# Term sums as accumulating transposes, and two normalisations moved to ScalarE, in an attention and mixture-of-experts kernel

### Which function is being tuned?

```python
kv = jnp.einsum('bhil,bhjl->bijhl', k_, v_)
y = irfft(rfft(kv, n=2*L) * rfft(ssm_kernel, n=2*L), n=2*L)[..., :L]
out = y + kv * D[None, None, None, :, None]
out = jnp.einsum('bijhl,bhil->bjhl', out, q_)          # sum over i, q_ = layernorm(x)
x = x + out
x = x + moe_ffn(layernorm(x), gate_w, ...)             # 8 experts, top 2, and a shared expert
```

### Which lines change?

The 28 summing matmuls are marked as transposes (they still accumulate in PSUM). The two normalisations, (x - mean) * rstd on VectorE, become one ScalarE activation each, x * rstd + shift, with shift = -mean * rstd from one more GpSimd operation. ScalarE's order becomes: reverse the context, extend k, (a piece of the weights), normalise q, keep the turned result, normalise x2, extend q.

```diff
@@ gpsimd, rstd_of(which, moments_done, eps_done, rstd_done, shift_done)
                     pool.tensor_tensor(rstd[:, which, u, :], var_eps[:, which, u, :], power[:, :], ALU.pow)\
                         .then_inc(rstd_done, 1)
+                    pool.wait_ge(rstd_done, n)
+                    pass_waits(pool, s)
+
+                    pool.tensor_scalar(shift[:, which, u, :], moments[:, which, u, 0:1], rstd[:, which, u, :], -1.0,
+                                       ALU.mult, ALU.mult).then_inc(shift_done, 1)
@@ tensor, sum_terms
                         mm = pe.matmul(ps_sum[:, lb * P:(lb + 1) * P], halves[:, u, lb, k, :], ident[:, :],
-                                       start=(k == 0), stop=(k == terms - 1))
+                                       start=(k == 0), stop=(k == terms - 1), is_transpose=True)
@@ scalar
+            def norm_q(pair, u):
+                n = no(pair, u)
+                act.wait_ge(q_shift, n)
+
+                act.wait_ge(q_turned, n)
+                act.activation(qn[:, u, :], x_in[:, u, :], ACT.Identity, bias=shift[:, 0, u, :], scale=rstd[:, 0, u, :])\
+                   .then_inc(q_done, 1)
+
+            def norm_x2(pair, u):
+                n = no(pair, u)
+                act.wait_ge(n_shift, n)
+
+                act.wait_ge(xn_turned, n)
+                act.wait_ge(xn_stored[u], 16 * pair + 16)
+                act.activation(xn[:, u, :], x2[:, u, :], ACT.Identity, bias=shift[:, 1, u, :], scale=rstd[:, 1, u, :])\
+                   .then_inc(xn_done, 1)
+
-            run_skewed(act, H, [(0, backwards), (0, extend_k), beside(act, split.high),
-                                (6, keep_turned), (1, extend_q)], peeled=5)
+            run_skewed(act, H, [(0, backwards), (0, extend_k), beside(act, split.high), (1, norm_q),
+                                (6, keep_turned), (5, norm_x2), (1, extend_q)], peeled=5)
@@ vector
-            def norm_q(pair, u):
-                n = no(pair, u)
-                dve.wait_ge(q_rstd, n)
-
-                dve.wait_ge(q_turned, n)
-                dve.tensor_scalar(qn[:, u, :], x_in[:, u, :], moments[:, 0, u, 0:1], rstd[:, 0, u, :],
-                                  ALU.subtract, ALU.mult).then_inc(q_done, 1)
-
-            def norm_x2(pair, u):
-                n = no(pair, u)
-                dve.wait_ge(n_rstd, n)
-
-                dve.wait_ge(xn_turned, n)
-                dve.wait_ge(xn_stored[u], 16 * pair + 16)
-                dve.tensor_scalar(xn[:, u, :], x2[:, u, :], moments[:, 1, u, 0:1], rstd[:, 1, u, :],
-                                  ALU.subtract, ALU.mult).then_inc(xn_done, 1)
-                                (4, add_x), (0, read_x), (4, read_x2), (1, norm_q), (5, norm_x2), (2, weigh((2, 3))),
+                                (4, add_x), (0, read_x), (4, read_x2), (2, weigh((2, 3))),
```

More of the change, by code:

```diff
@@ L381, in attention @@
         stats, moments = sb("stats", [P, 2, 2, 6]), sb("moments", [P, 2, 2, 2])
-        var_eps, rstd = sb("var_eps", [P, 2, 2, 1]), sb("rstd", [P, 2, 2, 1])
+        var_eps, rstd, shift = (sb(n, [P, 2, 2, 1]) for n in ("var_eps", "rstd", "shift"))
         power = sb("power", [P, 1])
@@ L392, in attention @@
         q_stats, q_moments, q_eps, q_rstd, q_done = (sem("q_" + n) for n in ("stats", "moments", "eps", "rstd", "done"))
+        q_shift, n_shift = sem("q_shift"), sem("n_shift")
         n_stats, n_moments, n_eps, n_rstd = (sem("n_" + n) for n in ("stats", "moments", "eps", "rstd"))
@@ L485, in _, with rstd_of @@
             pool.wait_ge(zeroed, 2)
-            def rstd_of(which, moments_done, eps_done, rstd_done):
+            def rstd_of(which, moments_done, eps_done, rstd_done, shift_done):
                 def stage(pair, u):
@@ L520, in _ @@
             run_skewed(pool, H, [beside(pool, split.load), beside(pool, split.reduce),
-                                 (1, rstd_of(0, q_moments, q_eps, q_rstd)),
-                                 (5, rstd_of(1, n_moments, n_eps, n_rstd)), (2, add_halves((0, 1))),
+                                 (1, rstd_of(0, q_moments, q_eps, q_rstd, q_shift)),
+                                 (5, rstd_of(1, n_moments, n_eps, n_rstd, n_shift)), (2, add_halves((0, 1))),
                                  (2, add_halves((2, 3)))], peeled=5)
@@ L623, in _ @@
             act.sem_inc(xnT_done, 2)
+            act.sem_inc(q_done, 2)
+            act.sem_inc(xn_done, 2)
             def backwards(pair, u):
@@ L666, in _ @@
             dve.sem_inc(kv_done, 2)
-            dve.sem_inc(q_done, 2)
             dve.sem_inc(prods_done, LB + 2)
             dve.sem_inc(x2_done, 2)
-            dve.sem_inc(xn_done, 2)
             dve.sem_inc(xT_lo_done, 2)
```

### What does the profiler show before the change?

How to read it: one execution, slowest core, us unless ns; L and a number is a source line. 1 busy time by engine, 2 the same in 40 slices (tenths; PEclk the granted TensorE clock), 3 DMA queues, 4 the chain that set the end, 5 groups by cost and what they waited for, 6 DMA issues and landing times. The chain is left out here.

```text
span 1533.2 us, 30342 instructions
## 1 busy us (share of the span) xinstructions
PE 1358.5 (89%) x8412; PEld 946.7 (62%) x8413; DVE 974.4 (64%) x2140; ACT 495.4 (32%) x956; POOL 490.3 (32%) x533
## 2 busy tenths in 40 slices
PE   2778999999999952898999896999999999997897
PEld 1567788888888842455555553666666666664454
DVE  2677888888888845566776664444444444442688
ACT  1112222222222111244344342444444444443232
POOL 1455656566666620333333331000000000001563
PEclk9899999999999975899999998999999999999999
DMA  4234464646454422465555662222222222222897
GB/s 133 81 108 129 125 179 130 182 128 179 134 177 131 142 88 108 173 196 189 191 191 198 200 200 88 76 82 84 87 83 84 86 82 82 82 82 81 309 335 254
DMA packets 105569, 217.27 MB, mean 142 GB/s; under 512 B 13152, under 2 KB 13152, under 8 KB 105536
## 3 DMA queue, kind: packets, MB, share of 16 engines
q1 hardware_dynamic: 89376, 161.68, 34.0%
q0 software_dynamic: 16160, 55.19, 10.6%
HBM read 122.37 MB, written 94.45 MB: 141 GB/s over the span
## 5 line engine op out<-in xcount | busy, mean ns | idle before, releaser
L575 PE MATMUL a_ps_y<-a_kv,a_toep 128*128 128x288 f32 x1280 | 338.7, 422 | 40.1 <-DVE a_prods L765 37.6
L575 PEld LDWEIGHTS a_ps_y<-a_kv,a_toep 128*128 128x128 f32 x1280 | 247.2, 197 | 109.0 <-issue 37.6
L986 PE MATMUL e_ps_gu<-gu_hi,e_xT 128*128 x1152 | 282.4, 314 | 0.0
L965 POOL DMA_INDIRECT l_g<-y_sorted,slots x64 | 64.3, 1005 | 523.4 <-POOLq L794 484.9
L510 POOL TENSOR_TENSOR a_halves<-a_prods 128x512 f32<-128x512 f32 x128 | 175.4, 1380 | 142.3 <-DVE a_prods L765 142.1
L986 PE MATMUL s_ps_gu<-shared_gu_hi,s_xT 128*128 128x352 f16 x768 | 191.0, 318 | 11.0 <-DMA s_xT<-xT_rows 11.0
L986 PE MATMUL e_ps_gu<-gu_lo,e_xT 128*128 x576 | 180.7, 314 | 0.0
L1093 DVE SCALAR_TENSOR_TENSOR e_hid<-e_ps_gu,scales,e_gated 128x352 f32<-128x352 f32 x72 | 42.0, 584 | 172.3 <-PE e_ps_gu L986 172.3
L986 PEld LDWEIGHTS e_ps_gu<-gu_hi,e_xT 128*128 128x128 f16 x1152 | 113.1, 98 | 52.9 <-issue 0.4
L1022 PE MATMUL e_ps_y<-down_hi,e_hT 128*128 (+1 forms) x432 | 140.3, 379 | 1.0 <-ACT e_hT L1061 1.0
L986 PE MATMUL s_ps_gu<-shared_gu_lo,s_xT 128*128 128x352 f16 x384 | 122.1, 318 | 0.0
(11 more groups left out here) (174 smaller groups left out, 2286.5 us busy)
## 6 DMA issues: line engine op xcount, KB each, us to landing
x_sorted<-a_zero SPq DMA_DIRECT2D x72, 256.0 KB, 4.9
e_x<-x_sorted SPq DMA_DIRECT2D x72, 256.0 KB, 2.6
y_sorted<-e_y SPq DMA_DIRECT2D x72, 256.0 KB, 2.0
a_c_in<-in_ctx SPq DMA_DIRECT2D x32, 256.0 KB, 5.9
a_x_in<-in_x SPq DMA_DIRECT2D x32, 256.0 KB, 5.7
a_toep<-kpad SPq DMA_DIRECT2D x32, 256.0 KB, 5.9
a_x_again<-in_x SPq DMA_DIRECT2D x32, 256.0 KB, 3.5
x_rows<-a_x SPq DMA_DIRECT2D x32, 256.0 KB, 3.1
```

Source lines behind the costliest of these rows:

```text
L575: mm = pe.matmul(out, toep[:, u, t], kv[:, u, r, :].rearrange("p b n -> p (b n)"), start=(ib == 0), stop=(ib == lb))
L965: pool.indirect_dma_start(out=g[:, m % SL, k, :], out_offset=None, in_=y_dram[:, :], in_offset=bass.IndirectOffsetOnAxis(ap=slots[:, k, t: ...
L986: mm = pe.matmul(out, xT[:, x_slot(w), a, kb, :], b[:, bass.ds(e, 1), kb, k * F:(k + 1) * F].rearrange("p a f -> p (a f)"), start=(kb == 0 ...
```

### What were the times without the change?

| | before |
|---|---|
| median of 3 runs | 1534.68 us (1531.59 to 1534.95) |
| the profiled execution's own time | 1534.91 us |
| its span | 1533.2 us |
| TensorE matmul busy | 1358.5 us (89%) |
| TensorE weight load busy | 946.7 us (62%) |
| VectorE busy | 974.4 us (64%) |
| ScalarE busy | 495.4 us (32%) |
| GpSimd busy | 490.3 us (32%) |
| summing matmuls (L589), x896 | 105.4 us, 275 ns each |

### What happened to the run time?

New time over old: 1.0077, so slower.

The changed kernel takes 1545.26 us (median of 7 runs, 1539.34 to 1552.14); beside it the kernel before took 1533.22 us (7 runs, 1529.16 to 1534.95). The ratio is 1.0077, with a 95% interval of 1.0059 to 1.0095: slower by some 12 us.

A forecast was written before the change was run, and what follows sets the result against it. The prediction took TensorE to set the pace in the steady part of the attention stage. It summed 1534.7 - 2.5 - 1 to about 1531.5 us, rounded up to 1532 us for Toeplitz load waits, range 1522 to 1541.

The forecast's parts named there:

- 28 summing matmuls, spaced 0.112 us, against transposes at 0.109 us, so 0.08 us saved a head: Attention stage, TensorE: marking the sums as transposes saves only spacing, 28 x 0.003 us per head, 2 to 3 us over 32 heads.
- TensorE sets the pace in the looped heads: Steady part of the attention stage: TensorE is busy 98.98 of 100 us, VectorE 86.79; one head takes 15.0 to 15.6 us.
- The normalisations leave VectorE in a gap and bring nothing: Steady heads: 0.55 and 0.54 us per head leave VectorE, which still waits 1.50 us for the convolution; TensorE gains nothing.
- 0 to 4 us back in the first heads, since VectorE no longer waits for rstd: First heads and drain, where shared-weight pieces hold up VectorE and GpSimd: 0 to 4 us back, up to 1 us lost in drain.
- Slower by over 0.2% 0.20: Whole kernel: chance 0.20 of being slower by over 0.2%, beside 0.36 for faster by over 0.2% and 0.44 for within 0.2%.

### Why was the prediction wrong?

**The main cause.** The change frees 1.60 us of TensorE time in each of 32 heads (the sums' records go from 28 to 14, from 3.13 to 1.53 us between the starts of the first sum and of the next work). In the unrolled first heads TensorE does not set the pace: in the first 200 us it waited 33.0 us for VectorE before the change and 44.3 us after it, and VectorE has pieces of the shared weights to split there: 3.64 us of that lie right ahead of the sixth head's products, and it waited 18.1 us for GpSimd's part in it. The freed time became idle time ahead of the long convolution, the granted clock fell (ahead of the sixth head's from 1.00 at 130 to 134 us to 0.50 at 136 to 142 us), and the convolution took 8.5 to 10 us where it had taken 7.0 in the heads whose gap had been short. VectorE waits for that convolution, 35.8 us in the first 200 us where it had been 9.6, so its loop grew too. Shown by: the transposes alone make the kernel 10 us slower (ratio 1.0067, 1.0050 to 1.0084), the normalisations alone by an amount that may be nothing (1.0012, 0.9997 to 1.0028); useless matmuls in the gaps of the first heads bring the changed kernel from 1545.26 to 1533.11 us, with a clock of 1.00 in place of 0.87 in the first 200 us; doing the sums twice over, which gives TensorE its old work back, brings it to 1536.69 us.

The gap ahead of the long convolution and its duration, in us, in one execution of each kernel, at the same heads:

| kernel | 4th head | 6th head | 8th head | 31st head |
|---|---|---|---|---|
| before | 1.75: 7.03 | 0.72: 7.03 | 1.39: 7.06 | no gap: 7.03 |
| normalisations alone | 1.76: 7.03 | 1.29: 8.71 | 2.41: 8.75 | no gap: 7.03 |
| whole change, sums done twice | 1.82: 7.03 | 1.74: 7.03 | 2.36: 8.75 | no gap: 7.03 |
| transposes alone | 3.34: 8.64 | 2.79: 8.44 | 2.57: 8.75 | 1.64: 8.72 |
| whole change | 3.46: 8.48 | 3.01: 9.99 | 3.85: 9.63 | 1.65: 8.71 |

In the 4th and the 31st head the transposes divide these five kernels cleanly: with the sums' old TensorE time in place the gap is short or absent and the convolution takes 7.03 us, without it the gap is longer and it takes 8.48 to 8.72 us. Outside the table there is one exception: with the Toeplitz load issued earlier in the changed kernel, the 31st took 7.03 us after 1.65 us of waiting. In the 6th and the 8th the normalisations alone are enough for a fall, so those heads decide nothing about the transposes.

With the longer gap ahead of the 6th head, 3.01 us where it had been 0.72, the same 28 records went from 7.03 to 9.99 us. After short gaps they were not slow every time: with the Toeplitz load issued earlier in the changed kernel, 12 of 19 took 8.74 or 8.75 us after waits of 1.1 us behind small matmuls, and the others 7.06 us.

**Step by step.**

- "28 summing matmuls, spaced 0.112 us, against transposes at 0.109 us, so 0.08 us saved a head": wrong by a factor of 20, and the first of the two steps that failed. The spacings were right: the 14 transposes of the changed kernel, 1.69 us at 272 ns each in the head at 413 us, follow one another every (1.69 - 0.272) / 13 = 0.109 us. The count was not: 4 + 4 + 4 + 2 terms are 14 matmuls, which left 28 records a head before and 14 as transposes. The profile had said so: 896 records of the sums over 32 heads are 28, and the code makes 14. The saving was 1.60 us a head. This slip alone would not have put the forecast too low, since a larger saving was taken to make the kernel faster; but it hid the gaps. With 28 transposes a head, which is what the sum had costed, the kernel took 1536.69 us, inside the range. (The sum itself comes to 1531.2 us, and not 1531.5.)
- "TensorE sets the pace in the looped heads": right, but only by a little. With 1.60 us less work it waited for the Toeplitz load, 25.8 us in 20 heads, where it had waited 1.9 us. The load sits in its queue behind a reload that waits for VectorE's addition of x (175.3 us in 20 waits between 200 and 500 us), and takes 5.4 us to land (median, 200 to 500 us). A head went from 15.28 to 15.06 us. I had named this load as what would take back a saving of 2.5 us; it took back six sevenths of a saving 20 times as large.
- "The normalisations leave VectorE in a gap and bring nothing": right for the looped heads. With them alone moved, a looped head took 15.27 us, and the whole kernel 1.0012 (0.9997 to 1.0028) of the time before. One activation took 0.80 us, against 0.55 us on VectorE, and was in time: it ended at 415.30 us and TensorE turned its result at 419.76 us.
- "0 to 4 us back in the first heads, since VectorE no longer waits for rstd": it did not come, and this is the step that turned the sign. The prediction had no term for TensorE time that falls free where TensorE is not the limit. Up to the ninth long convolution the changed kernel lost 6.5 us. The waits for rstd are gone from VectorE's list (11.5 us in the first 200 us before), but it now waited 35.8 us there for TensorE's convolution, where it had waited 9.6; with the normalisations alone moved that wait is 33.8 us, so VectorE's relief mostly turned into waiting. I had read VectorE's idle time there and not TensorE's: in the trace of before TensorE already waited 33.0 us for VectorE in the first 200 us, and four of its long convolutions from 57 to 155 us took 8.4 to 9.6 us, not 7.0. The last of the four stood behind a gap of 4.14 us, and the clock was 0.50 from 154.28 to 158 us. That was the warning that more idle time of TensorE there might cost clock.
- "Slower by over 0.2% 0.20": this is what came, and no term of the sum stands for a loss of clock. The kind of the matmuls did not cost it in the loop: with the sums done twice, and so 32 transposes in a row in every looped head, the clock stayed at 1.00 from 200 to 500 us. It fell where TensorE was idle, in the unrolled heads: 0.87 over the first 200 us with the whole change, 0.92 before.
- The range ended at 1541 us and the time was 1545.26 us: the first step had the freed time too small by a factor of 20, and the fourth had no price for it in the first heads.

**What stays open.** The profiled execution explains 4.5 us of loss, and the median run has 12. The mean granted clock of the seven runs was 0.940 to 0.946, and that of the runs of the kernel before 0.952 to 0.960, so the other runs probably lost more in the same way. In the traces of two variants some looped heads show it: after a wait of about 2 us for the Toeplitz load the short convolution took 4.8 us, not 3.2, once with the transposes alone, and twice, after 2.1 and 1.9 us, with useless matmuls added in the first heads. But there is a trace of one execution only of the changed kernel, and this is not shown for it. Where the 12 us lie is open for the same reason. In single traces the kernel with the normalisations alone reached the ninth long convolution 5.3 us later than the kernel before, the whole change 6.5 and the transposes alone 3.7 us later, which is not the order of their medians. And those useless matmuls repaired falls of the clock that the kernel before had as well (0.92 in the first 200 us, and 1.00 with them; the ninth start came 5.8 us ahead of its own), so the return to 1533.11 us does not prove that all 12 us were lost in those heads; no run adds them to the kernel before. Whether the normalisations cost 2 to 4 us, or nothing, is not settled either.

### What carries over to other kernels?

Ask of less work on TensorE which engine ends the wait. Where TensorE set the pace it brought 0.22 us a head here; where VectorE did, the gap grew and the clock fell: behind a gap of 3.01 us, and not 0.72, it was 0.50 from 136 to 142 us, the same 28 records took 9.99 us and not 7.03, and VectorE waited for them. Read the clock and the duration of the same matmuls in each stage before, and count a float32 matmul's records against the code before costing it; here 14 matmuls had left 28. If the gap can't be closed with real work, try cheap matmuls in it. Here the changed kernel with its Toeplitz load issued earlier took 1556.86 us, and 1519.44 us with matmuls that compute nothing in the gaps of its heads.

### What did the hardware show that I had not expected?

- The 14 sums of a head left 28 records as plain float32 matmuls of 128 x 128, 0.112 us from one to the next, and 14 as accumulating transposes, 0.109 us: 3.13 us of TensorE time as matmuls (516.83 to 519.96 us, before) and 1.53 us as transposes (519.28 to 520.81 us, after). The weight load of one record took 192 ns as a matmul and 141 ns as a transpose (means from 400 to 500 us).
- With the Toeplitz load issued earlier, the clock stayed at 1.00 from 415 to 422 us behind a gap of 1.12 us ahead of the long convolution, and was 0.50 from 431 to 433 us behind one of 1.14 us in the next head; over all 19 heads gaps of 1.11 to 1.14 us went both ways. In the changed kernel itself 20 gaps of up to 2.2 us ahead of the short convolution left it at 1.00.
- Transposes did not let the clock fall: 32 in a row, 3.5 us, in each looped head, with a granted clock of 1.00 between 200 and 500 us, when the sums were done twice.
